# Three GpSimd additions of a transformer-like chain moved into PSUM by transposing passes, and a copy to ScalarE

### What is the reference?

```python
x = x + attn(layernorm(x))      # attn: out = gelu(a @ W1.T) @ W2.T + a,  a = rms(heads)*g3 + heads
x = x + layernorm(x) @ ternary(W).T
x = x + fuse(layernorm(x))      # 4 layers of minGRU, both directions: scan over the tokens, then
                                # layernorm; hcat @ fusion_W.T + fusion_b
x = x + gelu(layernorm(x) @ w1 + b1) @ w2 + b2
```

### What was edited?

The attention's `at2` is no longer added to `xa`. Its transposed form `attT`, which the first product reads, is transposed back into the PSUM region of the second product (`w2`), and the product accumulates on it. `fusion_b` and `b2` come as columns; at the start they are spread into `row_t`, 128 equal columns for each half, and each fusion or last product begins with two transposing passes of them. `xr` becomes a copy of `xm` by ScalarE at the places in the order that GpSimd's addition had, which now waits for `x3` instead of `n3`. ScalarE's eviction of `attT` waits for `w2` of the tile before in place of `w1`. VectorE loses its waits for `xa` and `xb`.

```diff
     "pool": {
-        "A": {"rmsa": 8.029, "rmsb": 10.239, "rmsc": 13.783, "mv2": 16.885, "mv3": 22.304},
+        "A": {"rmsa": 8.029, "rmsb": 10.239, "mv2": 16.885, "mv3": 22.304},
-        "S": {"ln1": (-52.833, -36.524), "keep": (0.611, 4.057, 8.58, 12.611, 16.605, 20.278, 24.278, 28.022),
-              "f_ln": (32.171, 44.075), "xb": (37.524, 46.003)},
+        "S": {"ln1": (-52.833, -36.524), "f_ln": (32.171, 44.075)},
...
-            def a_rmsc(s, j):
-
-                pool.wait_ge(A["at2"].sem, A["at2"].at(s, j))
-                nc.gpsimd.tensor_tensor(xa[:, j], xa[:, j], at2[:, :], ALU.add).then_inc(A["xa"].sem, 1)
...
-            def m_keep(s, j):
-
-                pool.wait_ge(A["n3"].sem, A["n3"].at(s, j))
-                pool.wait_ge(M["x4"].sem, M["x4"].at(s + -1, j // 2))
-                nc.gpsimd.tensor_tensor(xr[:, j], xm[:, j], fb_row, ALU.add).then_inc(M["keep"].sem, 1)
...
-            def f_xb(s, q):
-
-                pool.wait_ge(Fv["n"].sem, Fv["n"].at(s, NT * q + NT - 1))
-                part = xf[:, NT * q:NT * q + NT]
-                nc.gpsimd.tensor_tensor(part, part, b2_row.unsqueeze(1).broadcast_to([P, NT, D]),
-                                        ALU.add).then_inc(Fv["xb"].sem, 1)
...
             def a_t2(s, j):
-                act.wait_ge(A["w1"].sem, A["w1"].at(s, j - 1))
+                act.wait_ge(A["w2"].sem, A["w2"].at(s, j - 1))
...
+            def m_keep(s, j):
+
+                act.wait_ge(A["x3"].sem, A["x3"].at(s, j))
+                act.wait_ge(M["x4"].sem, M["x4"].at(s + -1, j // 2))
+                nc.scalar.activation(xr[:, j], xm[:, j], ACT.Copy).then_inc(M["keep"].sem, 1)
...
+            for n in range(2 * C):
+                last = nc.vector.tensor_scalar(row_t[:, n], ones[:, :], row_cols[:, n:n + 1], None, ALU.mult)
+            step(last)
...
-                dve.wait_ge(A["xa"].sem, A["xa"].at(s, j - 1))
...
-                dve.wait_ge(A["xa"].sem, A["xa"].at(s, j))
...
-                dve.wait_ge(Fv["xb"].sem, Fv["xb"].at(s, q))
...
+            def turn_in(to, rows):
+
+                for c in range(C):
+                    nc.tensor.matmul(to[:, c * P:(c + 1) * P], rows[:, c], eye[:, :], is_transpose=True,
+                                     start=c == 0, stop=False)
...
             def a_w2(s, j):
                 pe.wait_ge(A["gelu"].sem, A["gelu"].at(s, j))
-                tile_product(free_for("w2", s, j, A["x2"]), [hT[:, c] for c in range(C)],
-                             [w12f[:, 1, c] for c in range(C)], A["w2"])
+                to = free_for("w2", s, j, A["x2"])
+                turn_in(to, attT)
+                tile_product(to, [hT[:, c] for c in range(C)], [w12f[:, 1, c] for c in range(C)], A["w2"], False)
...
+                turn_in(tu[j // 2][:, (j % 2) * D:(j % 2 + 1) * D], row_t[:, 0:C])
                 tile_product(tu[j // 2][:, (j % 2) * D:(j % 2 + 1) * D],
                              [hs[:, DIRS * q + n // C, n % C, j * P:(j + 1) * P] for n in range(DIRS * C)],
-                             [wfuse[:, n] for n in range(DIRS * C)], M["fuse"])
+                             [wfuse[:, n] for n in range(DIRS * C)], M["fuse"], False)
...
+                turn_in(pf[j % 2][:, 0:D], row_t[:, C:2 * C])
                 tile_product(pf[j % 2][:, 0:D], [hid[:, g, i * P:(i + 1) * P] for g in range(G)],
-                             [ff2[:, g] for g in range(G)], Fv["o"])
+                             [ff2[:, g] for g in range(G)], Fv["o"], False)
```

More of the change, by code:

```diff
@@ L111 @@
               "f_g": ((35.68, 36.68, 37.68, 38.68, 39.735, 40.689, 42.103, 42.946), (48.946, 49.946, 50.946,
-             51.946, 52.946, 54.003, 54.909, 55.79))},
+             51.946, 52.946, 54.003, 54.909, 55.79)),
+              "keep": (0.611, 4.057, 8.58, 12.611, 16.605, 20.278, 24.278, 28.022)},
     },
@@ L197, in build @@
         eye = sb("eye", P)
-        NCOL = 3 * C + G + NW * 2 * C
+        NCOL = 5 * C + G + NW * 2 * C
         cols = sb("cols", NCOL)
@@ L202, in build @@
         b1c = cols[:, 3 * C:3 * C + G]
[L203 to L207, removed]
+        row_cols = cols[:, NCOL - 2 * C:NCOL]
+        bgru = cols[:, 3 * C + G:NCOL - 2 * C].rearrange("p (u z c) -> p u z c", z=2, c=C)
+        rows = sb("rows", D + HD)
+        g3_row = rows[:, 0:D]
+        g2_row = rows[:, D:D + HD]
         bz_half = sb("bz_half", NW, C)
@@ L250, in build @@
         xr = sb("xr", NJ, D)
+        row_t = sb("row_t", 2 * C, P)
         nT = sb("nT", PAIR, C, T)
@@ L288, in build @@
             ("r2", NJ, nc.gpsimd), ("at1", NJ, nc.vector), ("at", NJ, nc.vector), ("ms3", NJ, nc.scalar), ("r3a", NJ, nc.gpsimd), ("r3", NJ, nc.gpsimd), ("gf", NJ, nc.scalar),
-            ("at2", NJ, nc.vector), ("xa", NJ, nc.gpsimd), ("t2", NJ, nc.tensor), ("e2", NJ, nc.scalar),
+            ("at2", NJ, nc.vector), ("t2", NJ, nc.tensor), ("e2", NJ, nc.scalar),
             ("w1", NJ, nc.tensor), ("gelu", NJ, nc.scalar), ("w2", NJ, nc.tensor), ("x2", NJ, nc.vector),
@@ L298, in build @@
             ("z", UC, nc.tensor), ("h", UC, nc.tensor), ("tz", UC, nc.scalar), ("th", UC, nc.scalar),
-            ("a", UC, nc.scalar), ("keep", NJ, nc.gpsimd), ("nb", UNITS, nc.vector), ("clip", UNITS, nc.vector), ("scan", UC, nc.vector),
+            ("a", UC, nc.scalar), ("keep", NJ, nc.scalar), ("nb", UNITS, nc.vector), ("clip", UNITS, nc.vector), ("scan", UC, nc.vector),
             ("t", UNITS * 2, nc.tensor), ("bn", UT, nc.vector),
@@ L305, in build @@
             ("bn", NJ, nc.vector), ("mv", NJ, nc.vector), ("neg", PAIR, nc.gpsimd),
-            ("rsa", PAIR, nc.gpsimd), ("rsb", PAIR, nc.gpsimd), ("rs", PAIR, nc.gpsimd), ("n", NJ, nc.scalar), ("xb", PAIR, nc.gpsimd), ("t", PAIR * C, nc.tensor), ("e", PAIR * C, nc.scalar),
+            ("rsa", PAIR, nc.gpsimd), ("rsb", PAIR, nc.gpsimd), ("rs", PAIR, nc.gpsimd), ("n", NJ, nc.scalar), ("t", PAIR * C, nc.tensor), ("e", PAIR * C, nc.scalar),
             ("g", PAIR * G, nc.tensor), ("hid", PAIR * G, nc.scalar), ("o", NJ, nc.tensor), ("out", NJ, nc.vector))}
@@ L312, in build @@
         prep_act, prep_pe = sem("prep_act"), sem("prep_pe")
-        N_PREP = 17
+        N_PREP = 18
         x_v = x.rearrange("(s j p) f -> s p j f", p=P, j=NT)
@@ L439, in f_ln @@
                 affine_tiles(f_rs, f_mv, LN_ADD, Fv["neg"], Fv["rsa"], Fv["rsb"], Fv["rs"], s, q)
-            def f_xb(s, q):
-                pool.wait_ge(Fv["n"].sem, Fv["n"].at(s, NT * q + NT - 1))
-                part = xf[:, NT * q:NT * q + NT]
-                nc.gpsimd.tensor_tensor(part, part, b2_row.unsqueeze(1).broadcast_to([P, NT, D]),
-                                        ALU.add).then_inc(Fv["xb"].sem, 1)
-            run_all(pool, "pool", {"ln1": a_ln1, "rmsa": a_rmsa, "rmsb": a_rmsb, "rmsc": a_rmsc, "mv2": a_x2,
-                                   "mv3": a_x3, "keep": m_keep, "mean": m_mean, "f_ln": f_ln, "xb": f_xb})
+            run_all(pool, "pool", {"ln1": a_ln1, "rmsa": a_rmsa, "rmsb": a_rmsb, "mv2": a_x2,
+                                   "mv3": a_x3, "mean": m_mean, "f_ln": f_ln})
         @block.scalar
@@ L617, in f_g @@
                     .then_inc(Fv["hid"].sem, 1)
-            run_all(act, "act", {"xn": a_xn, "t1": a_t1, "relu": a_relu, "v": a_v, "exp": a_exp, "sqa": a_sqa,
+            run_all(act, "act", {"keep": m_keep, "xn": a_xn, "t1": a_t1, "relu": a_relu, "v": a_v, "exp": a_exp, "sqa": a_sqa,
                                  "sqb": a_sqb, "g3": a_g3, "t2": a_t2, "w1": a_w1, "n2": a_n2, "t3": a_t3,
@@ L913, in transpose_tile, with tile_product @@
                 last.then_inc(A[name].sem, 1)
-            def tile_product(bank_ap, stationary, moving, done):
+            def turn_in(to, rows):
+                for c in range(C):
+                    nc.tensor.matmul(to[:, c * P:(c + 1) * P], rows[:, c], eye[:, :], is_transpose=True,
+                                     start=c == 0, stop=False)
+            def tile_product(bank_ap, stationary, moving, done, first=True):
                 n = len(stationary)
                 for c in range(n):
-                    last = nc.tensor.matmul(bank_ap, stationary[c], moving[c], start=c == 0, stop=c == n - 1)
+                    last = nc.tensor.matmul(bank_ap, stationary[c], moving[c], start=first and c == 0,
+                                            stop=c == n - 1)
                 last.then_inc(done.sem, 1)
@@ L1099 @@
                                                        "L1_ffn_b1")]
-                               + [biases.reshape(NW, 2, P, C).transpose(2, 0, 1, 3).reshape(P, -1)], axis=1),
-        "rows": np.concatenate([row(a[n]) for n in ("L1_attn_fusion_b", "L1_ffn_b2", "L0_attn_g3", "L0_attn_g2")],
+                               + [biases.reshape(NW, 2, P, C).transpose(2, 0, 1, 3).reshape(P, -1)]
+                               + [column(a[n]) for n in ("L1_attn_fusion_b", "L1_ffn_b2")], axis=1),
+        "rows": np.concatenate([row(a[n]) for n in ("L0_attn_g3", "L0_attn_g2")],
```

### What does the profiler show before the change?

The page is one execution under the profiler, slowest core; times in us unless marked ns, Lnnn a source line. Parts: engine busy times, 40 slices in busy tenths (PEclk is TensorE's granted clock), DMA queues, the critical chain, the costliest instruction groups (busy, mean ns, idle before and its releaser), DMA issues.

```text
span 4923.4 us, 67859 instructions
## 1 busy us (share of the span) xinstructions
PE 4458.2 (91%) x18178; PEld 2813.6 (57%) x18178; DVE 4463.7 (91%) x6937; ACT 3047.6 (62%) x5691; POOL 2535.3 (51%) x3108
## 2 busy tenths in 40 slices
PE   2578899999999999999998999999999999999998
PEld 1334556565566656656565665656566565656665
DVE  7999999999999999999999999999999999997442
ACT  1356666666666666666666766666666666666553
POOL 2656555555555555555555555565565555554111
PEclk7579999999999999999999999999999999999999
DMA  2000000000000000000000000000000000000000
GB/s 81 5 5 5 5 9 10 5 10 6 9 10 9 10 5 9 6 10 10 5 14 6 5 10 9 10 5 9 6 9 10 9 10 5 10 5 5 5 5 13
DMA packets 35632, 47.22 MB, mean 10 GB/s; under 512 B 1440, under 2 KB 34336, under 8 KB 34848
## 3 DMA queue, kind: packets, MB, share of 16 engines
q1 hardware_dynamic: 34368, 39.09, 2.4%
q10 hardware_dynamic: 864, 3.35, 0.2%
HBM read 25.66 MB, written 16.78 MB: 9 GB/s over the span
## 4 chain that ended last, share of the span: by engine, by line
PE 40%; DVE 30%; issue 17%; POOL 6%; ACT 5%; DVEq 1%; ACTq 0%; DMA 0%; POOLq 0%; SPq 0%
PE ph L985 8%; PE pf L919 7%; PE pz L985 6%; DVE gh L829 5%; PE a L919 5%; DVE prod L713 4%; DVE m_st L836 4%; PE pf L1041 4%; PE tu L1004 4%; DVE kv L721 4%; DVE wv L746 4%; PE tu L919 4%; PE tu L1015 3%; POOL m_rs L376 3%; POOL m_rs L384 2%
## 5 line engine op out<-in xcount | busy, mean ns | idle before, releaser
L564 ACT ACTIVATE ga<-pz,bz_half 128x512 f32<-128x512 f32 x512 | 358.0, 699 | 682.1 <-PE pz L985 675.4
L985 PE MATMUL ph<-hs,wgru 128*128 128x512 f32 x1536 | 751.4, 613 | 0.0
L588 ACT ACTIVATE mn<-tu,m_rs 128x256 f32<-128x256 f32 x1024 | 524.2, 569 | 366.4 <-POOL m_rs L384 365.4
L985 PE MATMUL pz<-hs,wgru 128*128 128x512 f32 x1536 | 724.1, 594 | 0.0
L829 DVE TENSOR_TENSOR_SCAN gh<-ga,gh 128x512 f32<-128x512 f32 x512 | 606.3, 1225 | 18.2 <-issue 13.9
L374 POOL TENSOR_TENSOR r<-ms,consts 128x16 f32<-128x16 f32 x128 | 139.7, 1091 | 891.5 <-DVE ms L753 891.5
L713 DVE TENSOR_TENSOR prod<-ve,qk 128x2048 f32<-128x2048 f32 x256 | 584.1, 2282 | 3.5
L721 DVE TENSOR_REDUCE kv<-prod 128x128 f32<-128x2048 f32 x256 | 583.3, 2278 | 3.4
L738 DVE TENSOR_TENSOR prod<-qk,kv 128x2048 f32<-128x2048 f32 x256 | 585.1, 2285 | 0.2
L746 DVE TENSOR_REDUCE wv<-prod 128x128 f32<-128x2048 f32 x256 | 578.2, 2259 | 0.4
L376 POOL TENSOR_TENSOR r<-r,neg_half 128x16 f32<-128x16 f32 (+1 forms) x256 | 553.3, 2161 | 20.0
(11 more groups left out here) (116 smaller groups left out, 8938.7 us busy)
## 6 DMA issues: line engine op xcount, KB each, us to landing
xa<-in_x SPq DMA_DIRECT2D x32, 512.0 KB, 3.9
out_x<-xf SPq DMA_DIRECT2D x32, 512.0 KB, 2.9
wgru<-in_wgru SPq DMA_DIRECT2D x1, 4096.0 KB, 23.5
ff<-in_ff ACTq DMA_DIRECT2D x2, 1024.0 KB, 11.1
w12f<-in_w12f ACTq DMA_DIRECT2D x1, 768.0 KB, 6.2
wqkv<-in_wqkv SPq DMA_DIRECT2D x1, 768.0 KB, 14.2
wfuse<-in_wfuse SPq DMA_DIRECT2D x1, 512.0 KB, 22.7
rows<-in_rows ACTq DMA_DIRECT2D x1, 392.0 KB, 2.9
```

The lines of the kernel that those rows point to most:

```text
L985: last = nc.tensor.matmul(zh[z][:, :], wgru[:, w, z, i, c * P:(c + 1) * P], src[:, i], start=i == 0, stop=i == C - 1)
```

### How fast was the old version?

| what | value |
|---|---|
| time, median of 3 executions | 4922.37 us (4921.75 to 4934.07) |
| the profiled execution: its time, its span | 4925.57 us, 4923.4 us |
| busy: TensorE, VectorE, ScalarE, GpSimd | 4458.2, 4463.7, 3047.6, 2535.3 us |
| chain that ended last, by engine | PE 40%, DVE 30%, issue 17%, POOL 6%, ACT 5% |
| mean granted clock of TensorE | 0.968 of full speed |
| GpSimd `xa + at2` (128x256, 128 times) | 148.2 us, mean 1158 ns |
| GpSimd `xm + fusion_b` (128x256, 128 times) | 102.5 us, mean 801 ns |
| GpSimd `xf + b2` (128x1024, 32 times) | 89.6 us, mean 2801 ns |
| ScalarE passes over 128x256: square of `wv`, `n3` | mean 423 ns, 611 ns |

### What did the forecast say?

TensorE and VectorE were taken to hold the kernel almost equally. From 4922 us, plus 34 for passes, plus 4 for the copy, minus 10 for removed waits, came 4950 us, with 4895 to 5000 us expected 8 times in 10.

### Did it help?

The kernel now needs 0.93% more time.

The changed kernel takes 4966.58 us (median of 4 executions, 4959.89 to 4977.70) where the kernel before took 4922.06 us beside it. The ratio is 1.0093 with a 95% interval of 1.0061 to 1.0124: slower by 0.9%, or 44.5 us. On a second chip the ratio was 1.0106 (1.0071 to 1.0140).

The account below looks back on a forecast made before the run.

Parts of the forecast that it names:

- The direction: Whole kernel: slower by over 0.3%, chance 0.55; within 0.3%, 0.23; faster by over 0.3%, 0.22.
- the main term: TensorE: 768 added transposing passes of 0.109 us, 84 us in all, about 34 us showing by its 40% of the chain.
- the copy's term: ScalarE: 128 copies, 64 us, mostly in idle time; a first copy stalled behind the previous pair's fusion adds 4 us.
- The additions on GpSimd: GpSimd: 288 additions removed, 340 us together, almost none on the path; removed waits give back perhaps 10 us.
- The way to the other side: GpSimd's small steps come sooner, saving 74 us, a quarter of its 6%: about 4882 us; chance of over 0.3% faster 0.22.

Follow-up runs that it names:

- run 169: Not a run's label: over the whole run, TensorE's wait for the normalised tiles was 169 to 175 us with the copy on ScalarE.

### Why was the prediction right, and where it missed?

The forecast was 4950 us in a range of 4895 to 5000 us, slower by over 0.3%; measured were 4966.6 us. The direction and the main term held; the copy's term was too small by 20 to 27 us.

**The two halves of the 0.93%.** The main cause is what the 768 transposing passes cost on TensorE, and next to it what the residual's copy cost by leaving GpSimd for ScalarE. Put into the kernel before by themselves, the passes made it 0.70% slower (4911.4 us for 4876.9 us on the same chip). Taking the attention's sum and `b2` off GpSimd gave 0.27% back (4899.0 us). With the copy moved to ScalarE as well it is the changed kernel, at 0.93% and on another chip 1.06%: another 0.5 to 0.6%. As the chips differ, these steps are differences of ratios, each good to some 0.2 to 0.4%.

**The passes: 34 us forecast, 34.5 us measured.** The step was to take the 0.109 us that a pass adds to a row of passes (0.87 us for eight), 84 us for 768, and to count 40% of it, TensorE's share of the chain that ended last. Passes of zeros in the kernel before cost just that, 34.5 us with an interval of 25 to 43 us; the agreement to half a microsecond is luck. Measured by taking the passes out of the changed kernel the figure is smaller, 0.45 to 0.58% (22 to 28 us), though that kernel also ran at a lower clock (0.958 to 0.964, against 0.965 to 0.970 before), which may hide a part of the gain. A second set of 768 passes cost 47 to 53 us, as TensorE's share of the chain rose to 53%. So the share sized the passes rightly to within a factor of 1.6, and it moves with the kernel.

**The copy on ScalarE: 4 us forecast, 24 to 31 us measured.** This is the step that failed. It said that 128 copies lie in ScalarE's idle time and that at most the first could stall. The copies were as short as forecast (409 ns median) and ScalarE never stood idle before one. But in the changed kernel with its copy on ScalarE the last GpSimd step of the recurrent norm, 0.20 us long, more often began within 0.04 us of the start of a 2.28 us product of VectorE and lasted until the product's end. That happened in 67 to 72 of 256 executions, against 35 and 44 with only the copy put back on GpSimd; the step's mean was 758 to 802 ns against 495 and 570 ns. TensorE's wait for the tiles behind it was over the whole run 169 to 175 us against 107 and 116 us, and its granted clock, which fell to the 1.2 GHz level behind such waits, had a mean of 0.966 to 0.967 against 0.970, an estimated 17 to 22 us of TensorE's time at full speed. With that step left out, the two places of the copy took 4795.6 and 4795.9 us. Moving the copies inside ScalarE's list changed nothing (ratio 1.0097).

So the copy's cost is there with the step and gone without it, and its place in ScalarE's list does not matter; the likely cause is a shift in when GpSimd meets VectorE. That the copy makes this shift is not shown. Whether its presence on ScalarE or its absence from GpSimd would do it was not separated, and two other kernels with the copy on ScalarE lack the shift: without the passes the step's mean was 628 ns, with the passes twice 636 ns, where the kernel before has 591 ns. The first of these was still 0.48% slower than before, and its lower clock, an estimated 34 us of TensorE's time, could account for that. This part of the cause stays open.

**The additions on GpSimd: 10 us back forecast, 12 us measured, for another reason.** The forecast said that the additions delay nothing that GpSimd feeds, since GpSimd stood waiting for VectorE ahead of every recurrent norm. That was borne out: those waits only became longer, 398.1 us for 329.8 us between 1000 and 4000 us. The 10 us were a guess for removed waits, with no row behind it. What the traces show is that the additions held VectorE: its pass of 1.22 us took up to 2.91 us beside one, and in the changed kernel none of that line takes over 1.23 us. Between the two kernels whose difference is the 12 us (the kernel before with the passes, 4911.4 us, and the changed kernel with its copy on GpSimd, 4899.0 us) VectorE's busy time fell by 23 us, from 4437.0 to 4414.4 us. That this is where the 12 us come from is likely, but no run separates it from the waits that VectorE lost.

**The way to the other side** was that GpSimd's small steps come sooner with 340 us less to do, and that a quarter of its 6% of the chain goes. The opposite came: its share rose to 7%. GpSimd had stood waiting for VectorE's statistics ahead of those steps, so its own work was not what made them late; the last of them were held beside VectorE's products. Nor does the share follow GpSimd's load: with the passes alone added to the kernel before, all additions still on GpSimd, it was 4%.

### What carries over to other kernels?

The work of one more pass was sized here by what it adds to a row of like passes (0.109 us, where its own duration read 0.27 us), times the share of its engine in the chain. That gave 34 us; the same 84 us of passes cost 34.5 us put into the kernel before, 22 to 28 us by taking them out of the changed kernel, and 47 to 53 us as a second set, so it is a first size and no more. Where GpSimd and VectorE work on SBUF at once, a GpSimd step has two durations, its own and that of the VectorE instruction it may start behind: look at the minimum and the maximum, not at the mean, and ask first which of them release others. Here leaving out one 0.2 us step, which the result needs, shortened the changed kernel with its copy on GpSimd by 2.2%, 108 us, where taking two additions off GpSimd gave 12 us. TensorE's wait behind the step fell by 76 us (107.2 to 31.0 us), and its mean clock rose from 0.970 to 0.975, an estimated 27 us of its time at full speed: a short wait of TensorE can cost twice, once as a wait and once in the clock behind it.

### What was unexpected of the hardware?

A GpSimd product of 128x4 numbers took 0.20 us or 2.32 us, the latter where a 128x2048 product of VectorE began 0.02 us before it. A VectorE pass over 128x1024 was held in its turn by a GpSimd addition that had begun 0.53 us earlier, 2.91 us for 1.22 us. Behind a wait of 3.23 us TensorE's granted clock was 0.56 over the next 3 us, and four products took 3.14 us for 1.88 us; in the two kernels that leave out the GpSimd step behind this wait it stayed at 1.00 from 1000 to 4000 us. Beside VectorE's 2.25 us reduction, which has one input, GpSimd's norm steps kept their usual 0.20 us and 1.0 us. The same kernel before took 4877 to 4922 us on different chips, a spread as large as the change itself, which is why kernels were compared within a set.
